# A transformer tower on one core: batch 0's norm and projection of layer 1 ahead of batch 1's, and ones rows and V's spare columns written by other means

## The chip, the cores and the metric

One core of one Trainium2 chip runs the whole program. The metric is the device time of one execution in microseconds. Beside the times there is one profiled execution with a trace of every engine; times on the trace count from the first instruction.

## What is computed

Two layers on h of 4096 rows by 128, four blocks each added to h after a layer norm: `h = conv(embedding(x))`, then

```
h = h + nystrom_attention(layernorm(h))                        # layer 0
h = h + shared_mlp(n) + bank_sp(n) + bank_fq(n), n = layernorm(h)
h = h + causal_attention(layernorm(h))                         # layer 1: B=2, T=2048, 8 heads of 16
h = h + tree_of_experts(layernorm(h))
```

A bank of layer 0 sends each token to one of 8 experts (128 → 512 → 128, gelu) and weighs the result with the gate. Layer 1's attention is `softmax(q k^T / 4)` with a causal mask, `q = n Wq^T + bq`, and so for k and v.

## The kernel before

Every engine has its own program, written out in order, and they meet at semaphores. The 4096 tokens are NC = 8 chunks of CH = 512, four for each of the two batches (CB = 4), a chunk being TC = 4 tiles of 128.

**Layer 0's experts.** GpSimd scatters normed token rows (xtm) into DRAM by expert (put[0] and put[1] count the scatters). While they travel, TensorE, ScalarE and VectorE make the shared MLP: VectorE's share() (lines 967 to 974) adds one chunk of it to h, eight in all. Then 80 blocks of 128 rows go through the experts (lines 1755, 1761, 1770 on TensorE, 1350 on ScalarE, 1022 to 1035 on VectorE), and GpSimd scatters each result to ytok in DRAM (line 1451, yb_stored). Last, SyncE brings the second bank's results back as y1, chunk by chunk (line 551, rows_loaded).

**Passage to layer 1.** VectorE scales the weights of Q (lines 1061, 1062) and casts the identity to bf16 (line 1063). Then, for each chunk c, it weighs y1 into h (weigh_expert, line 1053), takes the statistics (lines 696, 701), and one chunk later scales (lines 707, 711). ScalarE takes the root (line 717). TensorE turns the normed chunk (turn_pe, line 722), and ScalarE keeps it as xnT (line 727). Every norm below ends so.

For batch 0 the same loop holds the projection. first_projection(c) on TensorE (lines 1797 and 1802) makes Q, K and V of a chunk. Q and K are split into three bf16 parts, so that one bf16 product over 96 rows (six terms of 16) carries nearly the accuracy of fp32: ScalarE takes the first part (line 1360), VectorE the rest of it (line 1078), ScalarE the second part (line 1364), GpSimd the third (line 1469, p3_done). VectorE adds V (line 1068, add_v) to V1. Each head has 32 columns in V1: 16 of V, one of ones, 15 of zeros.

**The trip through DRAM.** The parts of all heads are stored to DRAM (store_parts, line 474, qk_parts) and loaded per head in another order of rows, into QD and KD (load_head, line 487): rows 0 to 47 are one DMA, 48 to 79 a second, 80 to 95 a third. Below them stand three more rows: in Q the maxima of each query (rows_of_maxima, line 579, from rows that TensorE and VectorE make, lines 1863 and 1155), in K ones, so that the score comes out with the maximum taken away. For the first pair of heads these loads go chunk by chunk. SyncE stores chunks 0 and 1 and loads Q of every chunk; ScalarE, after all of its norm work, loads K and stores chunks 2 and 3:

```python
            for c in range(CB):
                if c >= 1 and c + 1 < CB:
                    store_parts(act, c + 1)
                act.wait_ge(parts_stored[c], 32)
                for h in range(2):
                    load_head(act, h, 1, c * CH, (c + 1) * CH, first_loaded[c])
```

GpSimd sets the ones rows of K for all heads (line 1453) once its last scatter is out, then V's spare columns (lines 1459 and 1461).

**Attention.** ORDER is a list made once by schedule(): one piece of the maxima per tick (TensorE line 1823, read by VectorE, lines 1118 and 1121), and EXP_LAG = 14 ticks behind a chunk's last piece its scores (TensorE line 1844), which ScalarE turns into weights (line 1398) for the product with V (line 1856). All five engines walk through ORDER, each taking its own kinds. SyncE's entries are rows_of_maxima and the loads of the next pair of heads. Before the first entry TensorE waits for xnT of all eight chunks, for V1 and for the parts.

Of the kernel before, what the change touches and what calls it, by code (L numbers as in the profile page):

```python
# [14 lines left out]
B = 2  # L15
T = 2048
N = B * T
CH = 512
NC = N // CH
NT = N // P  # L20
# [26 lines left out]
BK = 2  # L47
# [170 lines left out]
def tower(nc, a):  # L218
    with ExitStack() as ctx:
# [251 lines left out]
        def store_parts(eng, c):  # L471
            for k in range(2):
                eng.wait_ge(p3_done, 2 * c + k + 1)
                eng.dma_start(qk_parts[k].ap()[:, c * CH // 2:(c + 1) * CH // 2].rearrange("(r p) c -> p r c", r=3),
                              parts_words(k, c).rearrange("p (r c) -> p r c", r=3)).then_inc(parts_stored[c], 16)
# [12 lines left out]

        blk = ctx.enter_context(nc.Block())

        @blk.sync
        def _(sp):
# [60 lines left out]
            for dst, src in ((mask, a["c_mask"]), (fold, a["c_fold"])):  # L553
                sp.dma_start(dst, src).then_inc(loaded3, 16)
            for c in range(2):
                store_parts(sp, c)
            for c in range(CB):
                sp.wait_ge(parts_stored[c], 32)
                for h in range(2):
                    load_head(sp, h, 0, c * CH, (c + 1) * CH, first_loaded[c])  # L560
# [174 lines left out]
        def _(dve):  # L735
# [278 lines left out]
            then(nc.vector.tensor_tensor(gate.rearrange("p t k -> p (t k)"), esum, keep, ALU.mult))  # L1014
            for c in range(shared[0], NC):
                share()

# [46 lines left out]
            for k in range(BK):  # L1064
                dve.wait_ge(put[k], 16 * NT)

# [18 lines left out]
            for c in range(NC + 1):  # L1085
                if c < NC:
                    dve.wait_ge(rows_loaded[c], 16 * (ALLB // XS + 1))
                    for q in range(TC):
                        last = weigh_expert(TC * c + q, 1, y1)
                    then(last)  # L1090
                    stats_dve(dve, 2, c)
                if c >= 1:
                    scale_dve(dve, 2, c - 1, x2(c - 1))
                if 3 <= c < CB + 3:
                    first_projection(c - 3)
            dve.wait_ge(loaded3, 16 * 5)
# [97 lines left out]
            dve.wait_ge(loaded3, 16 * (5 + 4))  # L1194
# [44 lines left out]
        def _(act):  # L1239
# [125 lines left out]
            for c in range(NC + 1):  # L1365
                if c < NC:
                    root_act(act, 2, c)
                if c >= 1:
                    keep_act(act, 2, c - 1, bank[6 + (c - 1) % 2])
                if 2 <= c < CB + 2:  # L1370
                    part1(2 * (c - 2))
                    part1(2 * (c - 2) + 1)
                if 3 <= c < CB + 3:
                    part2(2 * (c - 3))
                    part2(2 * (c - 3) + 1)
            for c in range(CB):
                if c >= 1 and c + 1 < CB:
                    store_parts(act, c + 1)
                act.wait_ge(parts_stored[c], 32)
                for h in range(2):  # L1380
                    load_head(act, h, 1, c * CH, (c + 1) * CH, first_loaded[c])
# [40 lines left out]
            act.wait_ge(loaded3, 16 * (5 + 4))  # L1422
# [9 lines left out]
        def _(pool):  # L1432
# [20 lines left out]
            nc.gpsimd.memset(KS[M_ROWS:S_ROWS, :, :], 1.0).then_inc(v1_cleared, 1)  # L1453
            for k in range(BK):
                pool.wait_ge(put[k], 16 * NT)
            for s in range(XS):
                pool.wait_ge(yb_stored[s], 16 * (ALLB // XS))
            pool.wait_ge(v1_cleared, 1)
            nc.gpsimd.memset(V1[:, :, :, D1 + 1:], 0.0).then_inc(v1_cleared, 1)
            pool.wait_ge(v1_cleared, 2)  # L1460
            nc.gpsimd.memset(V1[:, :, :, D1:D1 + 1], 1.0).then_inc(v1_cleared, 1)
            pool.wait_ge(v1_cleared, 3)

# [44 lines left out]
        def _(pe):  # L1508
# [296 lines left out]
            for c in range(NC):  # L1805
                if c >= 2:
                    pe.wait_ge(xnT_ready, NC + c - 1)
                turn_pe(pe, 2, c, lambda q: y1[:, TC * c + q, :], bank[6 + c % 2])
                if 1 <= c <= CB:
                    first_projection(c - 1)  # L1810
            pe.wait_ge(xnT_ready, 2 * NC)
            pe.wait_ge(v1_cleared, 3)
            pe.wait_ge(v1_copied, CB)

            def maxima(c, r, x):
                qt, s, w, h = x
                p, i = CHUNKS[c]
                if x == max_pieces(i)[0]:
                    pe.wait_ge(first_loaded[i] if p == 0 else pair_loaded[p % GP], 192 * max(1, p // GP + (p % GP > 0)))
                if r >= SB:  # L1820
                    pe.wait_ge(bank_read, r - SB + 1)
                u = (2 * p + h) % RING
                nc.tensor.matmul(bank[r % SB][:, 0:w], QS[0:M_ROWS, u, qt * P:(qt + 1) * P],  # L1823
                                 KS[0:M_ROWS, u, CH * s:CH * s + w], start=True, stop=True).then_inc(bank_filled, 1)
# [64 lines left out]
            for c in range(NC + 1):  # L1889
# [4 lines left out]
                if c == 1:  # L1894
                    pe.wait_ge(loaded3, 16 * (5 + 4))
# [48 lines left out]
def host(ins):  # L1944
# [54 lines left out]
    f["c_fold"] = fold  # L1999
    f["c_ones"] = np.ones((P, P), np.float32)  # L2000
# [26 lines left out]
```

## Time and profile before

| what | value |
|---|---|
| three runs | 1745.91, 1752.05, 1752.15 us, median 1752.05 |
| profiled execution, its own time | 1753.22 us |
| its span, first to last instruction | 1751.4 us |
| TensorE / VectorE / ScalarE / GpSimd busy | 1589.2 / 1044.9 / 812.3 / 277.9 us |
| mean granted clock of TensorE | 0.955 |

The span is 1.8 us shorter than the execution's time. TensorE's busy time counts pipelined matmuls whose ends are modelled. A granted clock of 1.00 is 2.4 GHz, one of 0.50 is 1.2 GHz. In the timeline a row is one instruction or a run of like ones: start, length, engine, line, out<-in, count, and in brackets the idle time ahead of it with what ended it. SPq and ACTq rows are issues of DMAs, not their transfers.

### The profile page before, as it was taken

The numbers are of one execution on the slowest core, as the hardware profiler recorded it, in microseconds if no ns is written. First come the engines' busy times: TensorE is split into PE (matmuls) and PEld (weight loads), VectorE is DVE, ScalarE is ACT, GpSimd is POOL, SyncE is SP. The second block draws the span as 40 slices with busy tenths as digits, with TensorE's granted clock in tenths as the row PEclk, the third lists the DMA queues.
The fourth block names the chain that finished last, engine by engine and source line by source line (L and its number), as shares of the span: only waits on it lengthen the run. The fifth ranks groups of instructions, "written<-read, shape, count | busy, mean of one in ns | idle before, by whom it ended". The sixth has DMA issues, their size and how long they took to land. (4 is left out here: it accounts for less than half of the span.)

```text
span 1751.4 us, 28333 instructions
## 1 busy us (share of the span) xinstructions
PE 1589.2 (91%) x8746; PEld 874.3 (50%) x8747; DVE 1044.9 (60%) x2824; ACT 812.3 (46%) x1663; POOL 277.9 (16%) x465
## 2 busy tenths in 40 slices
PE   6997879888999994469999999999779999999999
PEld 3684546666689994223333333333444444444443
DVE  7544476674434448777888888887433444344443
ACT  4433324342435552335667666667523333333333
POOL 0000000334314446211411212121200000000000
PEclk9999899999999997678999999999779999999999
DMA  2999400001611232220210001000241022202200
GB/s 110 171 117 127 50 19 1 26 21 47 242 29 60 61 109 75 68 76 30 82 38 19 25 34 38 25 14 2 97 99 33 22 54 54 48 9 52 54 7 6
DMA packets 122231, 98.53 MB, mean 56 GB/s; under 512 B 39273, under 2 KB 105710, under 8 KB 120950
## 3 DMA queue, kind: packets, MB, share of 16 engines
q1 hardware_dynamic: 114966, 85.19, 24.0%
q0 software_dynamic: 4608, 9.48, 1.5%
q10 hardware_dynamic: 2536, 2.36, 0.4%
q8 instruction: 62, 1.02, 0.3%
q14 instruction: 59, 0.48, 0.1%
HBM read 58.77 MB, written 38.04 MB: 55 GB/s over the span
## 5 line engine op out<-in xcount | busy, mean ns | idle before, releaser
L1230 DVE TENSOR_TENSOR arena_b<-arena_b,arena_a 128x512 f32<-128x512 f32 x256 | 177.1, 693 | 273.4 <-ACT arena_b L1428 263.9
L1121 DVE TENSOR_REDUCE arena_b<-low 128x1 f32<-128x512 f32 x384 | 252.3, 685 | 44.2 <-PE low L1823 40.0
L1398 ACT ACTIVATE arena_c<-high 128x512 f32<-128x512 f32 (+3 forms) x426 | 217.0, 540 | 97.0 <-PE high L1844 95.4
L1823 PE MATMUL low<-arena_a 96*128 96x512 bf16 (+3 forms) x640 | 227.2, 364 | 22.7 <-DMA arena_a<-qk_parts 10.8
L1428 ACT ACTIVATE arena_b<-low,arena_b 128x512 f32<-128x512 f32 x192 | 131.7, 687 | 212.2 <-PE low L1914 212.1
L1914 PE MATMUL low<-xnT,arena_a 128*128 128x512 f32 x384 | 196.8, 595 | 0.8 <-DVE arena_c L1211 0.8
L1823 PEld LDWEIGHTS low<-arena_a 96*128 96x128 bf16 x640 | 64.2, 101 | 217.8 <-DVE arena_b L1121 107.2
L1856 PE MATMUL high<-arena_c,arena_b 128*32 128x512 f32 (+3 forms) x1280 | 157.0, 546 | 0.5 <-ACT arena_c L1398 0.5
L1844 PE MATMUL high<-arena_a 99*128 99x512 bf16 (+3 forms) x426 | 149.0, 355 | 1.9 <-ACT arena_c L1398 1.8
L1398 ACT ACTIVATE arena_c<-low 128x512 f32<-128x512 f32 (+1 forms) x214 | 115.7, 541 | 52.4 <-PE low L1844 51.7
L1924 PE MATMUL low<-arena_b,arena_a 128*128 128x512 f32 x256 | 132.8, 601 | 5.5 <-DVE arena_b L1230 5.5
L1350 ACT ACTIVATE arena_b<-low,arena_b 128x128 f32<-128x128 f32 x320 | 91.2, 368 | 94.2 <-PE low L1761 94.2
L1118 DVE CUSTOM_DVE_ANT_0 arena_b<-low,arena_b 128x128 f32<-128x128 f32 (+3 forms) x256 | 118.8, 484 | 25.2 <-PE low L1823 15.9
L1924 PE MATMUL high<-arena_b,arena_a 128*128 128x512 f32 x256 | 130.7, 594 | 0.0
L1486 POOL TENSOR_SCALAR_AFFINE_SELECT arena_c<-arena_c 128x128 f32<-128x128 f32 (+1 forms) x256 | 76.6, 299 | 320.0 <-ACT arena_c L1398 243.1
L1914 PEld LDWEIGHTS low<-xnT,arena_a 128*128 128x128 f32 x384 | 73.3, 191 | 93.4 <-issue 92.3
L1444 POOL DMA_INDIRECT xbuf<-arena_b x64 | 62.9, 983 | 336.4 <-DVE arena_b L941 313.7
L1451 POOL DMA_INDIRECT ytok<-arena_b x80 | 77.2, 965 | 135.9 <-DVE arena_b L1035 133.5
L1770 PE MATMUL high<-arena_a,arena_b 128*128 x640 | 91.9, 287 | 0.2
L1761 PE MATMUL low<-arena_b 128*128 128x128 f32 x640 | 88.7, 282 | 3.2 <-DVE arena_b L1030 3.1
L1844 PE MATMUL low<-arena_a 99*128 99x512 bf16 (+1 forms) x214 | 76.4, 357 | 8.3 <-DMA arena_a<-arena_b 7.9
L1924 PEld LDWEIGHTS low<-arena_b,arena_a 128*128 128x128 f32 x256 | 48.8, 192 | 68.4 <-issue 61.4
(306 smaller groups left out, 2406.1 us busy)
## 6 DMA issues: line engine op xcount, KB each, us to landing
arena_a<-leaf_rows SPq DMA_DIRECT2D x8, 2048.0 KB, 14.1
xbuf<-arena_b SPq DMA_DIRECT2D x2, 7680.0 KB, 54.7
arena_a<-in_w SPq DMA_DIRECT2D x4, 2048.0 KB, 19.4
arena_a<-qk_parts SPq DMA_DIRECT2D x28, 192.0 KB
arena_b<-xbuf SPq DMA_DIRECT2D x80, 64.5 KB, 1.8
ytok<-arena_b SPq DMA_DIRECT2D x2, 2048.0 KB, 32.5
arena_a<-in_f SPq DMA_DIRECT2D x2, 2048.0 KB, 10.0
arena_a<-qk_parts SPq DMA_DIRECT2D x28, 128.0 KB
```

The source lines that it names most:

```text
L1118: nc.vector.tensor_tensor_reduce(out=junk[h][:, 0:w], in0=bank[r % SB][:, 0:w], in1=mask[:, CH - w:CH], scale=1.0, scalar=-3.0e38, op0=ALU ...
L1121: nc.vector.tensor_reduce(got, bank[r % SB][:, 0:w], X, ALU.max).then_inc(bank_read, 1)
L1230: nc.vector.tensor_tensor(h, h, pbc[:, c % 2, k // KF, :], ALU.mult).then_inc(weighed, 1)
L1350: nc.scalar.activation(hb[:, s % 2, q, :], bank[2 + s % 2][:, q * P:(q + 1) * P], ACT.Gelu, bias=b1s[:, s, q:q + 1]).then_inc(hb_ready, 1)
L1398: nc.scalar.activation(PT[:, n % WR, q0:CH], bank[SB + n % SB][:, q0:CH], ACT.Exp).then_inc(exp_done, 1)
L1428: nc.scalar.activation(hid[:, n % HB, :], hidden_bank(n), ACT.Gelu, bias=fb1[:, k // KF, k % KF:k % KF + 1]).then_inc(gelu_done, 1)
L1770: last = nc.tensor.matmul(bank[4 + s % 2][:, 0:P], hb[:, s % 2, q, :], w2[:, bass.ds(e, 1), q, :].rearrange("p e d -> p (e d)"), start=(q ...
L1823: nc.tensor.matmul(bank[r % SB][:, 0:w], QS[0:M_ROWS, u, qt * P:(qt + 1) * P], KS[0:M_ROWS, u, CH * s:CH * s + w], start=True, stop=True). ...
L1844: nc.tensor.matmul(bank[SB + n % SB][:, q0:CH], KS[0:S_ROWS, u, j * P:(j + 1) * P], QS[0:S_ROWS, u, i * CH + q0:(i + 1) * CH], start=True, ...
L1856: last = nc.tensor.matmul(bank[6 + c % 2][32 * k:32 * k + 32, q0:CH], V1[:, b * TB + j, 2 * g + h, :], PT[:, (GRP * n + k) % WR, q0:CH], s ...
L1914: nc.tensor.matmul(hidden_bank(n), f1[:, k // KF, (k % KF) * P:(k % KF + 1) * P], xnT[:, c * CH:(c + 1) * CH], start=True, stop=True).then ...
L1924: nc.tensor.matmul(bank[3 + c % 2], f2[:, q // KF, q % KF, :], hid[:, n % HB, :], start=False, stop=(q == HK - 1)).then_inc(used, 1)
```

## The change

- GpSimd's three memsets go. The ones rows of K come by a DMA of SyncE from a new constant, three rows of 8 x 1024 words. The readers wait for loaded3 at one count more.
- V's spare columns are cleared by VectorE: batch 0's after the sixth share, behind a wait for both scatters, batch 1's after the last norm.
- VectorE, ScalarE and TensorE norm chunks 0 to 3 and project each two steps behind (before: three), then norm chunks 4 to 7 without any projection.
- SyncE stores all four chunks and loads Q and K of chunks 0 to 2; ScalarE, after its norm work, loads only chunk 3.
- load_chunk takes the place of load_head for the first pair: ten DMAs a chunk in place of twelve, the rows 80 to 95 of both heads being one.

The diff, cut; in the order SyncE, VectorE, ScalarE, GpSimd, TensorE, host. The count in maxima's wait for first_loaded goes from 192 to 160, and three later waits for loaded3 go up by one load.

```diff
+        def load_chunk(eng, c):
+
+            ts = slice(c * CH // 2, (c + 1) * CH // 2)
+            for k in range(2):
+                src = qk_parts[k].ap().rearrange("(r h f) t -> r h f t", r=3, f=D1)[:, 0:2, :, ts]
+                dst = (QD, KD)[k][:, 0:2, ts]
+                for r0, r1, r in ((0, 3, 0), (3, 5, 1 - k), (5, 6, 2 - 2 * k)):
+                    for h in range(2 if r1 - r0 > 1 else 0):
+                        x = src[r:r + 1, h].to_broadcast([r1 - r0, D1, CH // 2]) if k == 0 else src[r:r + r1 - r0, h]
+                        eng.dma_start(dst[r0 * D1:r1 * D1, h], x).then_inc(first_loaded[c], 16)
+                    if r1 - r0 == 1:
+                        eng.dma_start(dst[r0 * D1:r1 * D1], src[r].rearrange("h f t -> f h t")).then_inc(first_loaded[c], 16)
...
-            for dst, src in ((mask, a["c_mask"]), (fold, a["c_fold"])):
+            for dst, src in ((mask, a["c_mask"]), (fold, a["c_fold"]), (KD[M_ROWS:S_ROWS], a["c_rows"])):
                 sp.dma_start(dst, src).then_inc(loaded3, 16)
-            for c in range(2):
-                store_parts(sp, c)
-            for c in range(CB):
+            store_parts(sp, 0)
+            store_parts(sp, 1)
+            for c in range(CB - 1):
                 sp.wait_ge(parts_stored[c], 32)
-                for h in range(2):
-                    load_head(sp, h, 0, c * CH, (c + 1) * CH, first_loaded[c])
+                load_chunk(sp, c)
+                if c + 2 < CB:
+                    store_parts(sp, c + 2)
...
+            def clear_v(b):
+                v = V1[:, b * TB:(b + 1) * TB]
+                nc.vector.memset(v[:, :, :, D1 + 1:], 0.0)
+                nc.vector.memset(v[:, :, :, D1:D1 + 1], 1.0).then_inc(v1_cleared, 1)
             for c in range(shared[0], NC):
                 share()
+                if c == NC - 3:
+                    for k in range(BK):
+                        dve.wait_ge(put[k], 16 * NT)
+                    clear_v(0)
...
-            for k in range(BK):
-                dve.wait_ge(put[k], 16 * NT)
...
-            for c in range(NC + 1):
+            def finish_expert(c):
+                dve.wait_ge(rows_loaded[c], 16 * (ALLB // XS + 1))
+                for q in range(TC):
+                    last = weigh_expert(TC * c + q, 1, y1)
+                then(last)
+                stats_dve(dve, 2, c)
+            for c in range(CB + 2):
+                if c < CB:
+                    finish_expert(c)
+                if 1 <= c <= CB:
+                    scale_dve(dve, 2, c - 1, x2(c - 1))
+                if c >= 2:
+                    first_projection(c - 2)
+            for c in range(CB, NC + 1):
                 if c < NC:
-                    dve.wait_ge(rows_loaded[c], 16 * (ALLB // XS + 1))
-                    for q in range(TC):
-                        last = weigh_expert(TC * c + q, 1, y1)
-                    then(last)
-                    stats_dve(dve, 2, c)
-                if c >= 1:
+                    finish_expert(c)
+                if c > CB:
                     scale_dve(dve, 2, c - 1, x2(c - 1))
-                if 3 <= c < CB + 3:
-                    first_projection(c - 3)
-            dve.wait_ge(loaded3, 16 * 5)
+            for s in range(XS):
+                dve.wait_ge(yb_stored[s], 16 * (ALLB // XS))
+            clear_v(1)
+            dve.wait_ge(loaded3, 16 * 6)
...
-            for c in range(NC + 1):
-                if c < NC:
+            def turned(c):
+                keep_act(act, 2, c, bank[6 + c % 2])
+            for c in range(CB + 3):
+                if c < CB:
                     root_act(act, 2, c)
-                if c >= 1:
-                    keep_act(act, 2, c - 1, bank[6 + (c - 1) % 2])
+                if 1 <= c <= CB:
+                    turned(c - 1)
                 if 2 <= c < CB + 2:
                     part1(2 * (c - 2))
                     part1(2 * (c - 2) + 1)
-                if 3 <= c < CB + 3:
+                if c >= 3:
                     part2(2 * (c - 3))
                     part2(2 * (c - 3) + 1)
-            for c in range(CB):
-                if c >= 1 and c + 1 < CB:
-                    store_parts(act, c + 1)
-                act.wait_ge(parts_stored[c], 32)
-                for h in range(2):
-                    load_head(act, h, 1, c * CH, (c + 1) * CH, first_loaded[c])
+            for c in range(CB, NC + 1):
+                if c < NC:
+                    root_act(act, 2, c)
+                if c > CB:
+                    turned(c - 1)
+            act.wait_ge(parts_stored[CB - 1], 32)
+            load_chunk(act, CB - 1)
...
-            nc.gpsimd.memset(KS[M_ROWS:S_ROWS, :, :], 1.0).then_inc(v1_cleared, 1)
-            for k in range(BK):
-                pool.wait_ge(put[k], 16 * NT)
-            for s in range(XS):
-                pool.wait_ge(yb_stored[s], 16 * (ALLB // XS))
-            pool.wait_ge(v1_cleared, 1)
-            nc.gpsimd.memset(V1[:, :, :, D1 + 1:], 0.0).then_inc(v1_cleared, 1)
-            pool.wait_ge(v1_cleared, 2)
-            nc.gpsimd.memset(V1[:, :, :, D1:D1 + 1], 1.0).then_inc(v1_cleared, 1)
-            pool.wait_ge(v1_cleared, 3)
...
             for c in range(NC):
+                if c == CB:
+                    first_projection(CB - 1)
                 if c >= 2:
                     pe.wait_ge(xnT_ready, NC + c - 1)
                 turn_pe(pe, 2, c, lambda q: y1[:, TC * c + q, :], bank[6 + c % 2])
-                if 1 <= c <= CB:
+                if 1 <= c < CB:
                     first_projection(c - 1)
             pe.wait_ge(xnT_ready, 2 * NC)
-            pe.wait_ge(v1_cleared, 3)
+            pe.wait_ge(v1_cleared, B)
+            pe.wait_ge(loaded3, 16 * 6)
...
+    f["c_rows"] = np.full((3, RING, T // 2), 0x3F803F80, np.uint32).view(np.float32)
```

## Rows read from the trace of the kernel before

**Rows 1.** The page, busy time of each engine
```profile
PE 1589.2 (91%) x8746; PEld 874.3 (50%) x8747; DVE 1044.9 (60%) x2824; ACT 812.3 (46%) x1663; POOL 277.9 (16%) x465
```

**Rows 2.** Busy time by windows: PE, PEld, DVE, ACT, POOL, PEclk, DMA share, GB/s
```profile
680.00:700.00 20.00, 1.08 (x4) 0.71 (x4) 19.75 (x36) 2.08 (x4) 17.36 (x3) 0.50 0.43 123
...
800.00:900.00 100.00, 96.58 (x563) 37.43 (x561) 84.23 (x242) 65.78 (x137) 32.70 (x61) 0.97 0.16 53
```

**Rows 3.** The timeline, from the last expert on: start, us, engine, line
```profile
679.78 13.75 POOL L1453 MEMSET arena_a<- 3x16384 bf16 x1
...
679.81 13.80 DVE L1063 CAST arena_b<-ident 128x128 bf16<-128x128 f32 x1
...
683.91 9.71 DVE L1053 SCALAR_TENSOR_TENSOR hT<-arena_c,arena_b,hT 128x128 f32<-128x128 f32 x4
...
693.69 0.87 DVE L696 BATCH_NORM_STATS2 stats<-hT 128x6 f32<-128x128 f32 x4
```

**Rows 4.** The timeline of VectorE, one step of the norm
```profile
702.03 1.14 DVE L1053 SCALAR_TENSOR_TENSOR hT<-arena_c,arena_b,hT 128x128 f32<-128x128 f32 x4
...
704.58 1.12 DVE L711 TENSOR_SCALAR arena_c<-hT,mv,ln_sd 128x128 f32<-128x128 f32 x4
```

**Rows 5.** The timeline, two blocks of turn and projection
```profile
708.13 0.68 DVE L1068 TENSOR_TENSOR arena_b<-high,arena_b 128x512 f32<-128x512 f32 x1
...
714.31 1.09 PE L722 MATMUL high<-ident,arena_c 128*128 128x128 f32 x4 [3.48 <-DVE arena_c L711]
...
718.11 0.69 ACT L1360 ACTIVATE arena_b<-low,arena_b 128x512 bf16<-128x512 f32 x1 [0.29 <-PE low L1797]
...
719.81 0.63 PE L722 MATMUL high<-ident,arena_c 128*128 128x128 f32 x4 [0.84 <-DVE arena_c L711]
...
722.20 0.69 ACT L1360 ACTIVATE arena_a<-low,arena_b 128x512 bf16<-128x512 f32 x1 [0.17 <-PE low L1797]
```

**Rows 6.** The timeline, a weighing beside GpSimd, and VectorE's last scale
```profile
728.14 2.92 DVE L1053 SCALAR_TENSOR_TENSOR hT<-arena_c,arena_b,hT 128x128 f32<-128x128 f32 x4
...
733.72 1.12 DVE L711 TENSOR_SCALAR arena_c<-hT,mv,ln_sd 128x128 f32<-128x128 f32 x4
```

**Rows 7.** The timeline of the queues, loads of Q and K; the line of these loads
```profile
722.41 7.68 SPq L487 DMA_DIRECT2D arena_a<-qk_parts  x12
...
736.11 4.33 ACTq L487 DMA_DIRECT2D arena_a<-qk_parts  x6
...
746.66 10.96 ACTq L487 DMA_DIRECT2D arena_a<-qk_parts  x12
...
L487 ACTq DMA_DIRECT2D arena_a<-qk_parts x24: 426/688/1300, 736.1 to 757.1; - x24
```

**Rows 8.** The timeline, first maxima to first scores
```profile
742.65 0.59 PE L1823 MATMUL low<-arena_a 96*128 96x128 bf16 x3 [6.59 <-DMA arena_a<-qk_parts]
...
745.90 0.69 DVE L1118 CUSTOM_DVE_ANT_0 arena_b<-low,arena_b 128x512 f32<-128x512 f32 x1
...
749.67 1.14 PE L1823 MATMUL low<-arena_a 96*128 96x512 bf16 x3 [4.22 <-DMA arena_a<-qk_parts]
...
753.58 0.27 DVE L1155 CAST arena_b<-low 24x128 bf16<-24x128 f32 x1
...
753.72 3.29 PE L1823 MATMUL low<-arena_a 96*128 96x256 bf16 x7 [0.20 <-DVE arena_b L1121]
...
757.29 1.54 SPq L579 DMA_DIRECT2D arena_a<-arena_b  x2
...
763.30 0.61 PE L1844 MATMUL low<-arena_a 99*128 99x512 bf16 x1 [6.29 <-DMA arena_a<-arena_b]
```

**Rows 9.** VectorE's memset; a share; GB/s in 1 us slices from 460
```profile
L747 DVE MEMSET arena_b<- 128x1024 f32 x1 | 0.9, 912 | 0.2 <-issue 0.2
...
494.48 0.69 DVE L971 TENSOR_TENSOR hT<-high,hT 128x512 f32<-128x512 f32 x1 [5.78 <-PE high L1731]
...
GB/s 344 102 84 66 66 37 29 66 0 0 0 66 66 66 66 55 36 66 56 59 18 0 0 0 0 0 0 0 0 0 0 0 0 0 0 0 0 0 0 0
```

More of the change, by code:

```diff
@@ L1192, in _ @@
                     scale_dve(dve, 3, c - 1, x3(c - 1))
-            dve.wait_ge(loaded3, 16 * (5 + 4))
+            dve.wait_ge(loaded3, 16 * (6 + 4))
             dve.wait_ge(node_mm, 1)
@@ L1421, in _ @@
             nc.scalar.activation(node, node, ACT.Sigmoid).then_inc(node_sig, 1)
-            act.wait_ge(loaded3, 16 * (5 + 4))
+            act.wait_ge(loaded3, 16 * (6 + 4))
             for n in range(NC * HK):
@@ L1818, in maxima @@
                 if x == max_pieces(i)[0]:
-                    pe.wait_ge(first_loaded[i] if p == 0 else pair_loaded[p % GP], 192 * max(1, p // GP + (p % GP > 0)))
+                    if p == 0:
+                        pe.wait_ge(first_loaded[i], 160)
+                    else:
+                        pe.wait_ge(pair_loaded[p % GP], 192 * max(1, p // GP + (p % GP > 0)))
                 if r >= SB:
@@ L1894, in _ @@
                 if c == 1:
-                    pe.wait_ge(loaded3, 16 * (5 + 4))
+                    pe.wait_ge(loaded3, 16 * (6 + 4))
                 if c >= 1:
```

## Prediction

> **What bounds the kernel now.** Busy time first: TensorE works 91% of the span, so time is lost only where it stops [rows 1]. The windows find the place: 1.08 us busy of 680 to 700 at half clock, against 96.58 of 100 in the attention stage behind it [rows 2]. This is the passage from the experts of layer 0 to the attention of layer 1. It ends when the first scores run, at 763.30 [rows 8]; from there the written order goes on with few waits. What counts is how much earlier that instruction comes.
>
> Four things fill the passage. (1) VectorE stands still from 679.81 to 693.61: its 128x128 cast lasts 13.80 us beside GpSimd's memset of the ones rows, 13.75 us. The first weighing has begun at 683.91, so its rows had landed by then, and the statistics follow only at 693.69 [rows 3]. (2) Norm of all eight chunks with four projections between, until VectorE's last scale ends at 734.84 [rows 4 to 6]. (3) ScalarE's queue loads K, but these issues stand behind all its norm work: from 736.11 to 740.44, so the first maxima start at 742.65, though SyncE had issued Q for two chunks by 730.1 [rows 7, 8]. (4) After chunk 0's maxima TensorE gets K of chunk 1 only at 749.67, runs to 757.01, then waits until 763.30 for the rows of the maxima, which SyncE issued at 757.29 behind its loads [rows 8].
>
> **The change, part by part,** on the trace's clock.
>
> *Ones rows by DMA.* The POOL memset goes. VectorE's first statistics come at 683.91 + 1.1 of weighing = 685.0 in place of 693.69: 8.7 us earlier. The other seven loads of such rows follow on the same queue. A chunk of 256 KB is needed every 3.6 us (a weighing at 702.03, the scale of the same step done at 705.70 [rows 4]), 71 GB/s, where the queues have moved up to 344 [rows 9]: none is late. The new DMA writes 98 KB to three partitions, one more SP issue near 688. Nothing like it is in the trace. From below: 0. From above: the twelve loads of 722.41 moved 384 KB in some 7.7 us, 50 GB/s, with 48 partitions or fewer each [rows 7]; scaled to 3 of 48 partitions, 3.1 GB/s, it takes 32 us and lands by 720. Its first reader is at 741: I take nothing.
>
> *V's columns, batch 0,* move to VectorE between two shares. A memset of 128x1024 took 0.912 us [rows 9], 0.89 ns an element, so 1920 + 128 elements are 1.8 us. The next share finds VectorE idle for 5.78 us, which covers it. It first waits for both scatters: the transfers of the window from 460 end 21 us into it, at 481, and VectorE gets there some 6 us before 494.48 [rows 9]. Nothing. Were a scatter late, two shares and then the experts would wait behind it, us for us.
>
> *V's columns, batch 1:* another 1.8 us of VectorE, after its last scale. Beside it TensorE and ScalarE turn and keep chunk 7, 1.1 + 0.6 us, so 0.1 us shows.
>
> *Order of the norm.* Up to scale of chunk 1 all is as before, 8.7 us earlier. Then VectorE goes straight to the projection of chunk 0; it used to do chunk 3's norm meanwhile. The add of V, its last piece, ended at 708.81 [rows 5], hence 700.1 now. From there the chunks form a chain in which VectorE waits:
> - finish of 3 and scale of 2, 702.03 to 705.70 [rows 4]: 3.65 → 703.8
> - turn, keep, Q, K and two activations of ScalarE: from 714.31 to 718.80 in a block that starts at half clock, 4.5 us; then two pieces of VectorE of 0.7 each: 5.9 [rows 5] → 709.7
> - scale of 3, 1.2, and 1.2 for GpSimd's subtraction beside it (below) → 712.1; the same 5.9 → 718.0
> - the projection of 3 stands right behind on TensorE; ScalarE's and VectorE's last pieces for it come 3.3 later → 721.3.
>
> Here the clock is a choice. A block that begins at 1.2 GHz has its first turn at 1.09 us and takes 4.5; the next, in which the turn began less than 1 us after the last, ran at 2.4 GHz and its last activation ended 1.4 us sooner after its start [rows 5]. The new gaps are 3 to 5 us, like the one ahead of 714.31: I take the slow block. With the fast one the three links give 3 us back.
> The Trainium skill (TensorE: Matmul & The Clock Gate, Part 1) says that the array's clock is halved after idleness and comes back only under sustained work. By it the rearrangement, which cuts a busy stretch into bursts, pays for its gaps twice; the trace agrees at 714.31, and without that rule the sum would be 3 us lower.
>
> Batch 1's norm then takes 2.45 + 3 x 3.6 + 1.2 = 14.5 us, and GpSimd's last two pairs of subtractions lie at its start. A weighing beside such a pair took 2.92 us, against 1.14 alone [rows 4, 6]: 1.8 a pair, 3.6 for two → 739.4. Turn and keep of chunk 7: 741.2. **First maxima at 741.3**, against 742.65.
> By the Trainium skill (SBUF — State Buffer, Who interferes with whom) a VectorE operation with two SBUF inputs waits out a GpSimd one that reads SBUF. Taken strictly, the weighing waits for all four subtractions and the sum is about 0.5 us later.
>
> *Stores and loads.* Chunk 1's parts need chunk 2's activations first (712.1 + 4.5 = 716.6) and then some 3.2 us of casts and subtractions, 719.8; SyncE has both stores out at 720.3. A chunk is now ten loads on one queue. They carry the bytes of twelve before, which took 7.68 us with SP alone [rows 7]; by count ten are 6.4, by bytes 7.7, and I take 7.2, since four of the twelve were the small ones. So chunk 0 is issued by 727.5 and landed 2.2 us later (740.44 to 742.65 before [rows 7, 8]): 729.7. Chunk 1, behind a pair of stores of 0.8: 735.5, landed 737.7; chunk 2: 743.5, landed 745.7. ScalarE loads chunk 3 from 741.2 to 748.4. All are there when their maxima come; (3) and the first half of (4) are gone. What is late next is VectorE.
>
> *First scores.* Chunk 0's maxima took from 742.65 until VectorE had read the last at 746.59, 3.95 us; from 749.67 to the point where scores are due, 7.34 us [rows 8]. 741.3 + 3.95 + 7.34 = 752.6. The rows of the maxima: VectorE had copied them at 753.85, 4.2 us after 749.67 [rows 8]; now 749.5. SyncE has been idle since 743.5, so the second goes out at 750.3. It lands 2.2 us later, as chunk 0's K did on a free queue, or 5.2, as 758.1 to 763.30 behind twelve loads [rows 8]. I take 3.1, nearer the free queue, since only chunk 3's loads are in flight: 753.4. **Gain: 763.3 − 753.4 = 9.9 us.**
>
> **Sum.** The profiled execution took 1753.22 (span 1751.4 and 1.8 around it), 1.2 above the median of the runs shown. It should take 1743.3; against the median, 1752.05 − 9.9 = **1742 us**, 0.57% less. A measurement tells about 0.5%, 8.8 us, from no change: I am only just beyond it.
>
> **Rivals.**
> - *The stop comes back as waits (no measurable change).* The 8.7 us are won, but the tight order costs VectorE more than I count. In the old order it would end at 734.8 − 8.7 = 726.1; I have 739.4 already. If each of four projections costs 1 us more, maxima start at 745.3, and scores at 757.4 to 759.5 (rows landed 3.1 or 5.2 us after issue): gain 4 to 6, 1746 to 1748. For it: nearly all of the norm lies on one chain now. Against: each link is read from a row.
> - *The clock holds and GpSimd slips between.* 3 us off the projections and 1.5 off the contention: scores at 748.9, gain 14.4, 1738. For it: TensorE's blocks come closer together once it is warm. Against: half clock ahead of 714.31.
> - *Slower: one queue carries thirty loads.* SP and ACT shared them; now the rows of the maxima stand behind all thirty of SP. At 0.72 us each this ends at 743.5, 6 us before it matters. With both queues at work twelve took 10.96 us, 0.91 each, and the dearest single one 1.30 [rows 7]. At 1.3 for all: 720.3 + 39 + 1.6 = 760.9, the rows land at 764.8, 1.5 us later than before: 1753.5. It decides from 1.25 us an issue; at 1.6 it is 1763. For it: the new loads have another shape (one head broadcast; heads inside partitions). Against: 7.68 for twelve on the same queue.
> - *It doesn't do what it says:* VectorE's stop has another cause than the memset, and all else stays: then the new chain costs 13.3 and the loads give some 10 back, 1752 to 1756. Against: the two ended within 0.1 us [rows 3].
>
> **Chances.** Forecast, gain 8.8 to 12: 0.48. The clock holds, more than 12: 0.12. Waits come back, gain under 8.8: 0.33. One queue, or another cause: 0.07, of which 0.05 is beyond +0.5% and 0.02 within. Faster by over 0.5% 0.60, within 0.5% 0.35, slower 0.05. Range: up to 1750, where the first rival is doubled; down to 1735, the second and a run as quick as the lowest of the three before; some 1 in 10 is left out on either side.
>
> **What the profile after would show.** Right: no POOL memset near 680 and VectorE's cast under 1 us; first statistics near 685; the add of V for chunk 0 ends near 700, for chunk 3 near 721; last scale near 739; first maxima near 741 with no wait for a load; a chunk's ten loads issued in some 7 us; first scores near 753 after about 1 us of waiting for the rows; from there to the end the same 988 us. Wrong: maxima later than 744; a wait for qk_parts ahead of chunk 1, 2 or 3; loads at over 1 us an issue; an attention stage that is longer by what the passage gained; a VectorE memset that delays the experts after 495.

## The result, and the profile after

| | before | after |
|---|---|---|
| median | 1751.84 us (1745.91 to 1753.33, 6 runs) | 1741.12 us (1732.53 to 1746.09, 6 runs) |
| profiled execution, own time and span | 1753.22, 1751.4 us | 1741.08, 1739.3 us |

The ratio is 0.9939, 95% interval 0.992 to 0.9958: 10.7 us faster, 0.6%, where 1742.0 was forecast. In the traces the passage into layer 1 gave it: TensorE has 5.74 us of work in the window that held 1.08 [rows 2], and the busy time of the attention stage from 800 to 900 is as before. Windows of the kernel after; columns as in [rows 2]:

```profile
680.00:700.00 20.00, 5.74 (x20) 3.66 (x20) 11.75 (x55) 4.72 (x8) 0.99 (x1) 0.57 0.45 131
700.00:720.00 20.00, 11.84 (x35) 7.23 (x36) 10.71 (x30) 6.41 (x12) 3.48 (x3) 0.74 0.12 40
720.00:740.00 20.00, 5.52 (x26) 3.90 (x24) 18.52 (x72) 6.24 (x13) 6.08 (x6) 0.63 0.46 155
740.00:760.00 20.00, 16.07 (x49) 4.57 (x47) 17.30 (x59) 5.51 (x10) 2.55 (x8) 0.51 0.19 63
800.00:900.00 100.00, 96.50 (x569) 36.56 (x570) 85.40 (x236) 66.76 (x139) 34.17 (x66) 0.98 0.18 61
```

VectorE's side of it, from the timeline of after (the lines answer to [rows 3 to 6]):

```profile
681.17 0.23 DVE L1086 CAST arena_b<-ident 128x128 bf16<-128x128 f32 x1
685.47 1.14 DVE L1076 SCALAR_TENSOR_TENSOR hT<-arena_c,arena_b,hT 128x128 f32<-128x128 f32 x4 [4.08 <-DMA arena_c<-ytok]
686.65 0.87 DVE L710 BATCH_NORM_STATS2 stats<-hT 128x6 f32<-128x128 f32 x4
...
698.70 0.75 DVE L1098 SCALAR_TENSOR_TENSOR ln_sq<-low,arena_b 128x512 f32<-128x512 f32 x1 [3.63 <-ACT arena_b L1390]
...
708.22 0.75 DVE L1098 SCALAR_TENSOR_TENSOR ln_xc<-low,arena_b 128x512 f32<-128x512 f32 x1 [3.64 <-ACT arena_b L1390]
...
716.64 0.75 DVE L1098 SCALAR_TENSOR_TENSOR ln_sq<-low,arena_b 128x512 f32<-128x512 f32 x1 [3.70 <-ACT arena_b L1390]
...
722.13 0.68 DVE L1088 TENSOR_TENSOR arena_b<-high,arena_b 128x512 f32<-128x512 f32 x1
722.73 2.24 DVE L1076 SCALAR_TENSOR_TENSOR hT<-arena_c,arena_b,hT 128x128 f32<-128x128 f32 x4
...
738.04 1.11 DVE L725 TENSOR_SCALAR arena_c<-hT,mv,ln_sd 128x128 f32<-128x128 f32 x4
739.50 1.66 DVE L1032 MEMSET arena_b<- 128x1920 f32 x1 [0.35 <-issue]
741.22 0.17 DVE L1033 MEMSET arena_b<- 128x128 f32 x1
```

The cast takes 0.23 us where it took 13.80 [rows 3]. The three waits of 3.6 to 3.7 us are new: VectorE now stands at ScalarE's cast three times, once a link. Then the queue and the first maxima and scores, which answer to [rows 7, 8]; the two fences are the timeline of SyncE and that of TensorE in the same kernel:

```profile
721.79 2.94 SPq L498 DMA_DIRECT2D arena_a<-qk_parts  x4
...
744.70 0.52 SPq L500 DMA_DIRECT2D arena_a<-qk_parts  x1
749.18 1.54 SPq L593 DMA_DIRECT2D arena_a<-arena_b  x2
```

```profile
741.48 0.58 PE L1851 MATMUL low<-arena_a 96*128 96x128 bf16 x3 [1.09 <-ACT xnT L741]
...
749.02 3.29 PE L1851 MATMUL low<-arena_a 96*128 96x256 bf16 x7 [0.20 <-DVE arena_b L1151]
753.51 0.61 PE L1872 MATMUL low<-arena_a 99*128 99x512 bf16 x1 [1.20 <-DMA arena_a<-arena_b]
```

First scores at 753.51, where they were at 763.30: 9.8 us of the 12.1 by which the span is shorter. The other 2.3 come behind the first scores. No maxima wait for qk_parts.

**A ruler for what follows.** VectorE's cast of the identity comes between 673.6 and 681.3 in the profiled executions below, though nothing that they change runs ahead of it but the clears of 1.8 us. So a whole time mixes two things, the start and the passage. The ratios in the last column hold several executions each; beside them each kernel is read, from one trace, by four distances from its own cast (the cast's start, from each timeline): to the end of the last scale, to the first maxima, to the first scores, and to the end of the span.

| kernel | cast | last scale ends | first maxima | first scores | end of span | ratio to before |
|---|---|---|---|---|---|---|
| before | 679.81 | 55.0 | 62.84 | 83.49 | 1071.6 | 1 |
| after | 681.17 | 58.0 | 60.31 | 72.34 | 1058.1 | 0.9939 |
| e1 | 681.20 | 45.7 | 53.58 | 74.65 | 1058.0 | 0.9952 |
| e2 | 678.24 | 68.0 | 70.29 | 81.98 | 1068.9 | 0.9986 |
| e3 | 673.62 | 45.5 | 47.84 | 64.04 | 1048.6 | 0.9864 |
| e13, e3 again | 681.29 | 45.5 | 47.83 | 64.18 | 1051.3 | 0.9901 |
| e7 | 677.13 | 57.7 | 65.00 | 85.45 | 1071.3 | 1.0010 |
| e8 | 678.58 | 59.0 | 61.35 | 74.74 | 1061.3 | 0.9933 |
| e9 | 678.03 | 45.5 | 47.78 | 60.62 | 1051.0 | 0.9901 |
| e10 | 673.68 | 55.0 | 57.32 | 70.76 | 1058.1 | 0.9912 |
| e11 | 681.23 | 45.5 | 47.44 | 61.32 | 1051.6 | 0.9886 |
| e12 | 675.49 | 45.2 | 47.11 | 59.98 | 1051.2 | 0.9872 |

### The profile page after: what moved, and what is told of

It reads as the page before. It is cut to its first block and busy times, and to the rows that moved or that the text cites. A ratio compares the mean times of both kernels' runs of the same rounds, so it can differ in the third digit from the quotient of the medians.

```text
span 1739.3 us, 28325 instructions
## 1 busy us (share of the span) xinstructions
PE 1591.9 (92%) x8746; PEld 875.7 (50%) x8747; DVE 1034.3 (59%) x2828; ACT 812.7 (47%) x1663; POOL 260.7 (15%) x462
## 5 line engine op out<-in xcount | busy, mean ns | idle before, releaser
L1783 PEld LDWEIGHTS low<-arena_b 128*128 128x128 f32 x640 | 78.9, 194 | 6.3 <-DVE arena_b L1046 4.7
```

What stands on the lines that cost most here:

```text
L1783: last = nc.tensor.matmul(bank[2 + s % 2][:, q * P:(q + 1) * P], w1s[:, s % 2, q * P:(q + 1) * P], xbT[:, s % 2, :], start=True, stop=True)
```

## The experiments

The change has three parts: the clears (GpSimd's memsets replaced), the order of the norm, the queues. The first four kernels take them apart.

**e1, the clears alone.** VectorE, ScalarE and TensorE have the order of before, SyncE and ScalarE its stores and loads.

```diff
-            for c in range(CB + 2):
-                if c < CB:
-                    finish_expert(c)
+            for c in range(NC + 1):
+                if c < NC:
...
-                load_chunk(sp, c)
+                for h in range(2):
+                    load_head(sp, h, 0, c * CH, (c + 1) * CH, first_loaded[c])
```

> The clears alone (ones rows by DMA, V's columns by VectorE), with the norm order and the queues of before. My theory: VectorE's stop beside the GpSimd memset was worth 8.7 us and everything behind it moves up by that: K loads start 8.7 us earlier, first scores 8.7 us earlier against the last expert, 1743 us, ratio 0.995. Rival (the order is what brings the gain): the loads and waits swallow the 8.7 us, first scores where they were, 1750 to 1752.

Measured: 0.9952 (0.9932 to 0.9973), first scores 8.84 us nearer the cast than before, 8.7 expected. The cast's 13.80 us cost 8.8 in the end and not all of 13.80: VectorE now waits 4.30 us for y1 from DRAM, which the stop had hidden.

**e2, order and queues with GpSimd's ones memset back.** V's spare columns stay with VectorE.

```diff
-            for dst, src in ((mask, a["c_mask"]), (fold, a["c_fold"]), (KD[M_ROWS:S_ROWS], a["c_rows"])):
+            for dst, src in ((mask, a["c_mask"]), (fold, a["c_fold"])):
...
+            nc.gpsimd.memset(KS[M_ROWS:S_ROWS, :, :], 1.0).then_inc(zeroed, 1)
```

> The new norm order and the new queues, with the GpSimd memset of the ones rows back. My theory: VectorE stands still for some 9 us again, all behind it is 8.7 us later than in the changed kernel, gain against before about 1 us: 1750 to 1751, ratio 0.999. Rival (order and queues bring the gain, the memset was hidden): 1741 to 1743.

Measured: 0.9986 (0.9964 to 1.0008), no difference from before that can be told. The stop is back to the hundredth; timeline of e2:

```profile
678.22 13.75 POOL L1486 MEMSET arena_a<- 3x16384 bf16 x1
678.24 13.80 DVE L1086 CAST arena_b<-ident 128x128 bf16<-128x128 f32 x1
...
692.12 0.87 DVE L710 BATCH_NORM_STATS2 stats<-hT 128x6 f32<-128x128 f32 x4
```

**e3, clears and queues, with the old order;** e13 is the same kernel once more.

```diff
-            for c in range(CB + 2):
-                if c < CB:
-                    finish_expert(c)
+            for c in range(NC + 1):
+                if c < NC:
...
-                if 1 <= c < CB:
+                if 1 <= c <= CB:
                     first_projection(c - 1)
```

> The clears and the new queues, with the norm order of before (batch 1's chunks between the projections). My theory: VectorE waits nowhere, so its last scale ends 13 us earlier than in the changed kernel, near 727; SyncE's loads of chunk 0 start near 715; the first maxima start near 729, first scores near 743 (each on a clock in which the last expert ends as in before), 20 to 22 us earlier than before: 1730 to 1732, ratio 0.988. Rival (batch 1 has to come behind, to hide the trip through DRAM): TensorE waits for loads of chunk 1 and 2 for 10 us or more, and the time is at or above that of the changed kernel, 1741 or more.

> The same kernel as e3_old_order_new_queues, once more, to learn which part of its 24.4 us against the kernel before belongs to it. Its span after VectorE's cast was 1048.6 against 1058.1 of the changed kernel and 1071.6 of the kernel before; the rest, 6.2 us against before, arose ahead of the cast, where all programs do the same work and the cast came between 673.6 and 681.2. Theory (the time ahead of the cast differs from one execution to the next): span after the cast 1048 to 1050 again, the cast anywhere from 673 to 682, and the ratio to before, which was 0.9864, between 0.986 and 0.991. Rival (the early part is the kernel's own): cast at 673.6 within 1 us and ratio 0.986 again.

Measured: 0.9864 (0.9837 to 0.9891), and 0.9901 (0.9876 to 0.9925) the second time. The first is clearly faster than the changed kernel (0.992 to 0.9958); the second interval touches that one by 0.0005. The passage repeats to 0.2 us (47.84 and 47.83, 64.04 and 64.18), but the cast stood 7.7 us later the second time: the early start, which e3 alone would have had me credit to the kernel, isn't its own. What belongs to it against the changed kernel is 12.5 us at the first maxima, 8.2 to 8.3 at the first scores, 7 to 9.5 at the end. Against before the scores are 19.4 us earlier; the theory had 20 to 22. Timeline of e3, queues and TensorE:

```profile
723.50 3.39 SPq L498 DMA_DIRECT2D arena_a<-qk_parts  x4
...
730.50 0.58 SPq L500 DMA_DIRECT2D arena_a<-qk_parts  x1
730.77 0.69 ACTq L500 DMA_DIRECT2D arena_a<-qk_parts  x1
731.13 1.54 SPq L593 DMA_DIRECT2D arena_a<-arena_b  x2
...
737.66 0.61 PE L1856 MATMUL low<-arena_a 99*128 99x512 bf16 x1 [5.00 <-DMA arena_a<-arena_b]
```

Here the maxima start so early that SyncE is late next: the rows of the maxima go out directly behind the last load of chunk 2, and TensorE waits 5.00 us for them, against 1.20 in the changed kernel. That is where 4 of the 12.5 us are lost.

**e7, clears and order with the old queues.**

```diff
-            for c in range(CB - 1):
+            for c in range(CB):
                 sp.wait_ge(parts_stored[c], 32)
-                load_chunk(sp, c)
+                for h in range(2):
+                    load_head(sp, h, 0, c * CH, (c + 1) * CH, first_loaded[c])
...
+            for c in range(CB):
+                if c >= 1 and c + 1 < CB:
+                    store_parts(act, c + 1)
+                act.wait_ge(parts_stored[c], 32)
+                for h in range(2):
+                    load_head(act, h, 1, c * CH, (c + 1) * CH, first_loaded[c])
```

> The clears and the new norm order, with the queues of before (K loaded and chunks 2 and 3 stored by ScalarE behind all of its norm work). My theory: ScalarE's first load starts when the norm is done, near 741, and from there to the first scores it takes the 27.2 us of before: scores near 768, 5 us later than before: 1756 to 1757, ratio 1.003. The order costs 13 us of VectorE and only the queues give it back. Rival (the order brings the gain by itself): 1741 to 1745.

Measured: 1.001 (0.9989 to 1.0031): the order takes back all that the clears gave. The scores come 2.0 us later than before, where the theory had 5. With e1, e3 and after it closes a square, first scores after the cast, clears in all four: old order 74.65 with the old queues and 64.04 with the new; new order 85.45 and 72.34. **The queues give 10.6 and 13.1 us, the order costs 10.8 and 8.3.** Each figure is the difference of two single traces, and the block of chunk 0 alone differs by 1.1 us between traces of the new order (see e10).

**e8, all forty loads on SyncE,** on the changed kernel.

```diff
-            for c in range(CB - 1):
+            for c in range(CB):
...
-            act.wait_ge(parts_stored[CB - 1], 32)
-            load_chunk(act, CB - 1)
```

> The changed kernel with chunk 3's ten loads on SyncE's queue too, behind chunk 2's; ScalarE loads nothing. It measures how far SyncE's queue is from the bound (the slower rival of the prediction). Theory (the queue has some 4 us of room: chunk 2's loads were out at 745.2, the rows of the maxima issued from 749.2): ten more loads at 0.7 us, 7 to 7.5 us, end at 752.3 to 752.7, the second of the two rows at about 754.2, landed 3.5 to 5 us later: first scores at 757.3 to 758.8 in place of 753.5, so 4 to 5 us slower than the changed kernel, ratio to the kernel before 0.996 to 0.997. Rival (the scores wait for something else, and the queue is no limit): scores within 1 us of 753.5 and the ratio stays at 0.994. Rival (a full queue costs more an issue): loads over 0.9 us each, scores after 760.

Measured: 0.9933 (0.9912 to 0.9953), where 0.996 to 0.997 was expected: the ratio shows no loss against the changed kernel, though in the trace the end is 3.2 us later. Timeline of e8, SyncE:

```profile
747.07 2.77 SPq L498 DMA_DIRECT2D arena_a<-qk_parts  x4
749.89 0.42 SPq L500 DMA_DIRECT2D arena_a<-qk_parts  x1
750.35 1.54 SPq L593 DMA_DIRECT2D arena_a<-arena_b  x2
```

The rows go out directly behind the loads, 71.8 us after the cast, and the scores come 2.4 us later than in the changed kernel. Of these, 1.0 was there at the first maxima, ahead of the ten loads in question (the block of chunk 0 was that much slower in this execution). Counted from the first maxima the rows are issued 10.4 us later in place of 7.7, so ten more issues, 6.55 us, delay them by 2.7: the queue had 3.8 us of room. The rows then land in 3.0 us in place of 4.3 (from the first issue: 753.32 − 750.35, 753.51 − 749.18). ScalarE's queue was empty here, which may be the reason; no run takes it alone. That leaves 1.4 us for the full queue. The theory had the room right and the loss, 4 to 5 us, some 3 us too dear.

**e9, K of chunk 2 on ScalarE's queue,** on e3, to free SyncE earlier.

```diff
-                load_chunk(sp, c)
+                load_chunk(sp, c, (0, 1) if c < CB - 2 else (0,))
...
+            act.wait_ge(parts_stored[CB - 2], 32)
+            load_chunk(act, CB - 2, (1,))
             act.wait_ge(parts_stored[CB - 1], 32)
             load_chunk(act, CB - 1)
```

> The old order of the norm with the new queues (the fastest so far: first maxima 47.8 us after VectorE's cast, first scores 64.0 after it), and K of chunk 2 moved from SyncE's queue to ScalarE's, ahead of chunk 3's. Theory: in that kernel SyncE is late next, its last load was out at 731.08 and the rows of the maxima at once behind it, with TensorE idle for 5.0 us until they landed. Five loads fewer are 3.4 us; the rows can go out from about 729.3. First scores 3 to 4.5 us earlier, 59.5 to 61 after the cast; ratio to the kernel before about 0.984. Rival (landing, not the queue, is what is late; ScalarE's loads run beside and slow it): the rows are issued earlier but land as before, gain under 1 us.

Measured: 0.9901 (0.988 to 0.9922). Scores come 3.4 us earlier than in e3, as expected, and the end doesn't: 1051.0, beside 1048.6 and 1051.3. The gain is given back one engine further. Timeline of e9:

```profile
734.17 2.76 ACTq L498 DMA_DIRECT2D arena_a<-qk_parts  x4
...
738.65 0.61 PE L1858 MATMUL low<-arena_a 99*128 99x512 bf16 x1 [1.02 <-DMA arena_a<-arena_b]
...
740.54 1.62 ACTq L500 DMA_DIRECT2D arena_a<-qk_parts  x1
742.19 1.28 ACT L1419 ACT_TABLE_LOAD   x1 [16.85 <-issue]
743.49 0.60 ACT L1419 ACTIVATE arena_c<-low 128x512 f32<-128x512 f32 x1
```

ScalarE issues DMAs until 742.16, loads its table for 1.28 us, and starts the first exponential 4.84 us after the scores began; in e3 it took 0.64 (738.30 after 737.66). The exponential is 65.5 us after the cast here and 64.7 there. The Trainium skill (DMA: Bandwidth & Descriptors, Issuing engines are not separate DMA queues) says that spreading DMAs over engines saves only the issuing time, which is usually small beside the transfer. Here it isn't small: ten loads keep an engine for 6.7 to 8 us, and both engines that issue them have the next step of the path behind them.

**e10, the gaps filled,** on the changed kernel: products whose results nobody reads keep TensorE at work behind the projections of chunks 0 and 1.

```diff
+                if 1 <= c <= 2:
+                    if c == 2:
+                        pe.wait_ge(v1_copied, 1)
+                    for _ in range(5 - c):
+                        nc.tensor.matmul(bank[4 + c % 2], wqkvT[:, 0, :], xnT[:, (c - 1) * CH:c * CH], start=True, stop=True)
```

> The changed kernel with idle products on TensorE in the two gaps of the chain: four of 128x128 by 128x512 fp32 behind the projection of chunk 0, three behind that of chunk 1, into a free bank; their results are not used. It tests the term of the sum that says the blocks of turn and projection run at half clock because of the gaps. Theory: TensorE's clock is 1.00 when chunks 2 and 3 are turned, turn 0.63 in place of 1.03 to 1.09, each block 4.5 to 3.1 us until its last cast; the adds of V of chunks 1, 2 and 3 come 1.4, 2.8 and 3.5 us earlier and the first maxima 2.5 to 3.5 us, ratio to before 0.992. Rival (the turn waits for VectorE, the block is made of hand-overs, the clock hardly counts): adds and maxima within 0.7 us of the changed kernel. Slower, if the fillers overrun the gap: at half clock the four take 6.8 us against a gap of 5.0, and the turn comes up to 2 us late.

Measured: 0.9912 (0.9886 to 0.9938), an interval that overlaps that of the changed kernel. Timeline of e10, turns of chunks 1, 2 and 3, and the windows of the same kernel with the granted clock in the third column from the end:

```profile
687.65 1.11 PE L736 MATMUL high<-ident,arena_c 128*128 128x128 f32 x4 [2.40 <-DVE arena_c L725]
...
698.32 0.63 PE L736 MATMUL high<-ident,arena_c 128*128 128x128 f32 x4 [1.02 <-DVE arena_c L725]
...
705.00 0.63 PE L736 MATMUL high<-ident,arena_c 128*128 128x128 f32 x4 [0.85 <-DVE arena_c L725]
```

```profile
687.00:693.00 6.00, 5.34 (x13) 3.28 (x14) 1.41 (x5) 1.96 (x3) 0.00 (x0) 0.50 0.01 3
693.00:700.00 7.00, 5.98 (x20) 3.11 (x19) 4.86 (x19) 1.03 (x3) 0.00 (x0) 0.95 0.00 0
700.00:710.00 10.00, 9.14 (x38) 5.16 (x37) 6.32 (x12) 5.93 (x11) 3.58 (x4) 1.00 0.23 79
```

With the gaps filled the clock is 0.95 and 1.00 (2.4 GHz), the turns take 0.63 us in place of 1.03 and 1.09, and the first maxima come 3.0 us nearer the cast. The adds of V come 0.6, 2.7 and 2.8 us nearer, where 1.4, 2.8 and 3.5 were expected. The 3.0 us understate what the fillers do: the block of chunk 0 lies ahead of them, and it was 1.1 us slower here, as in e8. From the add of V of chunk 0 to that of chunk 3 it is 21.8 us in the changed kernel, 22.0 in e8 and 18.0 here. Of the 3.0 us, 1.6 are left at the scores and nothing at the end. The rows of the maxima, issued 3.0 us sooner, take 5.7 us to land, behind loads of both queues, in place of 4.3 (2.60 us of waiting in place of 1.20). Why the 1.6 us go between scores and end is not settled. In the windows of this kernel 760 to 780 runs at a granted clock of 0.78, in the changed one at 1.00, and two executions of the e3 kernel differ by as much there (984.5 and 987.1 us).

**e11, V's batch 1 cleared by GpSimd,** on e9.

```diff
-            for s in range(XS):
-                dve.wait_ge(yb_stored[s], 16 * (ALLB // XS))
-            clear_v(1)
...
+            for s in range(XS):
+                pool.wait_ge(yb_stored[s], 16 * (ALLB // XS))
+            nc.gpsimd.memset(V1[:, TB:, :, D1 + 1:], 0.0).then_inc(v1_cleared, 1)
+            nc.gpsimd.memset(V1[:, TB:, :, D1:D1 + 1], 1.0).then_inc(v1_cleared, 1)
```

> The kernel with K of chunk 2 on ScalarE's queue, and V's spare columns of batch 1 cleared by GpSimd directly behind its last scatter instead of by VectorE ahead of the maxima. Theory of the 13.8 us cast (VectorE stands still for as long as a GpSimd memset runs): VectorE's cast waits for the GpSimd memset of 128x1920, about as long as that one takes (1.7 us if GpSimd is as quick as VectorE, 3 to 4 if half as quick), which is hidden, since y1 lands 4 us later. The first maxima come at the end of ScalarE's keep of chunk 7 and its 0.1, 0.4 us earlier than with VectorE's memset. So 0.4 us less in all, not to be seen in the ratio. Rival: GpSimd's memset is so slow that it delays the first weighing, and the passage is longer by its excess over 4 us.

Measured: 0.9886 (0.9858 to 0.9915), first maxima 47.44 in place of 47.78: 0.3 us, the price of clear_v(1). The memset took 1.70 us on GpSimd, as long as VectorE's 1.66. It says nothing on the cast, which came first: the memset waited for the last scatter and began 1.34 us after the cast.

**e12, the rows between Q and K of chunk 2,** on e3 with GpSimd's clear.

```diff
                 if kind == "turn":
                     rows_of_maxima(c, r)
+                    if c == 0:
+                        load_chunk(sp, CB - 2, (1,))
```

> The old order of the norm with the new queues and V's batch 1 cleared by GpSimd; on SyncE the rows of the maxima of chunk 0 are issued between Q and K of chunk 2, so that ScalarE's queue is left as it was (K of chunk 2 on ScalarE's queue only moved the delay: scores 3.4 us earlier, first exponential at the same time). Counted from VectorE's cast: without this edit rows issued at 57.5, scores at 64.0, the end at 1048.6; TensorE's product for the rows was read at 55.9. Theory: rows issued at 55.5 to 56, scores at 61.8 to 62.8 and ScalarE, whose table is loaded at 62.8, follows within 1.5 us; K of chunk 2 lands some 64, when its maxima are due; the end at 1046.3 to 1048. Rival: K of chunk 2 is now late and TensorE waits for it behind the first scores, the end at 1049 or later.

Measured: 0.9872 (0.9855 to 0.9889), scores at 59.98, 2 to 3 us sooner than the theory, the first exponential at 62.3, and the end at 1051.2: the rival came true. Timeline of e12, TensorE after its first scores:

```profile
735.47 0.61 PE L1860 MATMUL low<-arena_a 99*128 99x512 bf16 x1 [1.24 <-DMA arena_a<-arena_b]
...
740.66 0.61 PE L1839 MATMUL low<-arena_a 96*128 96x512 bf16 x1 [2.88 <-DMA arena_a<-qk_parts]
```

TensorE's wait of 2.88 us for K of chunk 2 is less than half of the 6.7 us by which the way from first scores to end is longer than in e3 (991.2 and 984.5); where the rest goes is not settled.

Thus e3, e9, e11 and e12 all end 1048.6 to 1051.6 us after the cast; the executions of one of them differ by 2.7 us, so they are not told apart. I got no further below them.

## Why the prediction came out

By its steps, with [rows 3 to 8] on one side and the table on the other; where a time of day is given, the 1.36 us by which after's cast was later are taken off.

- *The stop.* First statistics predicted 685.0, measured 685.3. Its rival, another cause, falls with e2: with the memset the long cast is back.
- *The chain.* V added at 700.1, 709.7, 718.0, 721.3 predicted; 699.6, 709.5, 718.3, 721.5 measured. The choice of the slow block was right for the turns of chunks 2 and 3, in after and also in e2, e7 and e8 (0.98 to 1.09 us). Timeline of after, TensorE:

```profile
704.72 1.03 PE L736 MATMUL high<-ident,arena_c 128*128 128x128 f32 x4 [4.95 <-DVE arena_c L725]
...
713.08 1.09 PE L736 MATMUL high<-ident,arena_c 128*128 128x128 f32 x4 [3.44 <-DVE arena_c L725]
```

Its reason, a gap like the one of 3.48 us ahead of 714.31, was thinner than it looked. In the same trace another turn, behind a gap of 3.40 us, took 0.63 us at a granted clock of 1.00 (724 to 727). Timeline of before, TensorE:

```profile
726.45 0.63 PE L722 MATMUL high<-ident,arena_c 128*128 128x128 f32 x4 [3.40 <-DVE arena_c L711]
```

By e10 the price is 3.9 us over the three links (21.8 to 22.0 against 18.0) where the sum had 3, though the first maxima show 3.0. The Trainium skill (TensorE: Matmul & The Clock Gate, Part 1) has the clock fall with idleness and rise under sustained work; with this the traces of after and of e10 agree, while the turn at 726.45 shows that the length of the gap just ahead does not tell alone.

- *The order costs 13.3 us* against the old one (739.4 against 726.1): measured 12.5 at the last scale (58.0 and 45.5).
- *GpSimd's subtractions: the term that was mis-sized.* Predicted 3.6 us for two pairs. The weighings took 2.24 and 2.00 in place of 1.14, 2.0 in all, so the last scale ended at 737.8 by the old clock, not 739.4. Timeline of e10, the same two weighings with the loss of 1.8 us in the first alone:

```profile
712.48 2.92 DVE L1076 SCALAR_TENSOR_TENSOR hT<-arena_c,arena_b,hT 128x128 f32<-128x128 f32 x4
...
716.64 1.11 DVE L1076 SCALAR_TENSOR_TENSOR hT<-arena_c,arena_b,hT 128x128 f32<-128x128 f32 x4
```

The Trainium skill (SBUF — State Buffer, Who interferes with whom) has a VectorE operation with two inputs in SBUF contend with a GpSimd instruction that reads SBUF. The prediction's strict reading, that the first weighing waits for all four subtractions, is not what after shows: it began at 722.73 and ended at 724.97, while they ran from 721.98 to 727.3. Of its four pieces, taken one by one, the third took 1.24 us beside a subtraction of 1.28 (723.48 and 723.28), and the fourth 0.34, begun at 724.63 between the second subtraction's end at 724.56 and the third's start at 724.71. Here a piece waits out one subtraction, and VectorE slips in before the next.

- *Clear of V, batch 1:* 0.1 us predicted, 0.3 by e11. Batch 0: hidden, the next share is still 3.35 us late from TensorE.
- *The ones rows by DMA:* nothing predicted; one issue of 0.35 us at 689.63, and no wait for it shows.
- *Loads.* Ten in 7.2 us predicted, 6.7, 7.0 and 7.6 measured; SyncE done at 743.9, predicted 743.5. The rows landed 3.5 us after the second issue, predicted 3.1.
- *First scores:* 753.4 predicted; 753.51, or 752.2 with the 1.36 us taken off. The subtractions, 1.6 too dear, less the clear and the landing of the rows, 0.2 and 0.4 too cheap, make up most of the rest. Against the cast the gain is 11.15 us where 9.9 was forecast, and the late entry took 1.36 off again: the closeness of 753.4 and 753.51 is in part chance.
- *"From there the same 988 us":* 985.8. In the trace of before the clock fell to 0.79 and 0.83 in the two windows behind 760; after has 1.00 and 0.91 there. Other kernels had from 983.4 (e1) to 991.2 (e12), so no cause is shown for the 2.3 us, and they belong to no term of the sum. The span's 12.1 us are 11.15 less 1.36 plus 2.3; the forecast had neither of the last two, and that they nearly cancel is luck.

The rivals that lost had true parts. Of *the clock holds and GpSimd slips between*, the second half came true: 1.6 us less contention, where it had 1.5. One queue can be the bound (in e3 it is). And *waits come back*: the order costs 8 to 11 us at the scores, but the prediction had counted that; what its forecast did not ask is whether the change would be better without the new order, which e3 answers.

## What to carry to other kernels

Take a change apart before you trust its sum: here clears and queues alone are worth 1.0 to 1.4%, and the new order takes 0.4 to 0.8% of it back. If an early stage varies from one execution to the next, measure from a mark behind it. And a late engine that is freed hands its delay to the next one on the path (SyncE, then ScalarE, then K of chunk 2): price that one first.

## What the runs showed that I had not expected

- The cast of 128x128 stood still for the whole memset of 3 partitions, 13.80 beside 13.75 us, in before and in e2. But a GpSimd memset is not dear in itself: the next one in before, 3.30 us long, cost the weighing beside it nothing (1.10 us, 1.14 alone). Timeline of before:

```profile
693.67 3.30 POOL L1459 MEMSET arena_b<- 128x3840 f32 x1
...
694.89 1.10 DVE L1053 SCALAR_TENSOR_TENSOR hT<-arena_c,arena_b,hT 128x128 f32<-128x128 f32 x4
```

A weighing beside GpSimd's subtractions, 1.3 us each, lost 0.9 to 1.8 us. In these rows it matters which two instructions meet, not only how long GpSimd's one is. Whether moving the one cast away from the memset would have won the 8.8 us of e1 was not tried.

- A plain DMA costs its issuing engine time of its own. In after the medians are 0.67 us (L498) and 0.42 (L500) on SyncE, 0.71 and 0.56 on ScalarE.
- All programs do the same work ahead of the cast but for the clears, yet its start spreads over 7.7 us, also for one and the same kernel (673.62 and 681.29). In the windows, e13 and after have granted clocks of 1.00, 0.93 and 0.95 in the first three hundreds, e3 0.98 in each. What decides between them was not tried.
